# A shared network between attention and experts, and expert blocks that add into the output by gather and put

**Profiler page.** How to read it: one execution, slowest core, us unless ns; L and a number is a source line. 1 busy time by engine, 2 the same in 40 slices (tenths; PEclk the granted TensorE clock), 3 DMA queues, 4 the chain that set the end, 5 groups by cost and what they waited for, 6 DMA issues and landing times.

```text
span 1175.2 us, 31229 instructions
## 1 busy us (share of the span) xinstructions
PE 950.1 (81%) x10109; PEld 834.2 (71%) x10110; DVE 667.1 (57%) x1475; ACT 637.3 (54%) x1505; POOL 317.4 (27%) x440
## 2 busy tenths in 40 slices
PE   3676667777776666640999999999999998999997
PEld 2566666666565555520898998999899897888886
DVE  4788888888888888843333323323323332455455
ACT  2766666666666666620655555554554553544542
POOL 5234444444444444330000000000000002445443
PEclk9778787777788888855999999999999999999999
DMA  4333222233223222115211111111111112333333
GB/s 137 106 111 98 95 92 84 97 98 98 94 93 98 86 95 96 46 54 184 65 56 45 45 54 46 43 54 53 36 54 54 43 37 89 103 106 124 118 107 100
DMA packets 84089, 96.71 MB, mean 82 GB/s; under 512 B 9416, under 2 KB 77648, under 8 KB 84048
## 3 DMA queue, kind: packets, MB, share of 16 engines
q1 hardware_dynamic: 73296, 75.01, 20.1%
q0 software_dynamic: 6144, 16.79, 4.4%
q10 hardware_dynamic: 4608, 4.37, 1.2%
HBM read 60.74 MB, written 35.39 MB: 82 GB/s over the span
## 4 chain that ended last, share of the span: by engine, by line
PE 43%; DMA 4%; DVE 3%; issue 1%; SPq 1%; ACT 1%; ACTq 1%; POOL 0%; DVEq 0%; POOLq 0%
PE ps L82 14%; PE ps L84 14%; PE ps L83 14%; DMA xg<-xnt_dram 2%; PE ps L1119 1%; DMA out<-og 1%; DMA b_sb<-in_b 1%; DVE og L1083 1%; SPq L882 0%; DVE cg L1080 0%; DVE cg L1075 0%; ACTq L924 0%; SPq L867 0%; ACT a L966 0%; ACT a_h L972 0%
## 5 line engine op out<-in xcount | busy, mean ns | idle before, releaser
L943 ACT ACTIVATE a<-ps,b_sb 128x256 f32<-128x256 f32 x312 | 130.5, 472 | 159.1 <-PE ps L84 156.6
L402 ACT ACTIVATE p<-ps,mx 128x128 f32<-128x128 f32 x512 | 142.9, 390 | 120.0 <-DVE mx L483 120.0
L82 PE MATMUL ps<-xbt_h,w_h 128*128 128x256 f16 x624 | 171.0, 274 | 3.4 <-DVE xbt_l L1035 3.4
L83 PE MATMUL ps<-xbt_l,w_h 128*128 128x256 f16 x624 | 170.9, 274 | 0.0
L84 PE MATMUL ps<-xbt_h,w_l 128*128 128x256 f16 x624 | 170.8, 274 | 0.0
L82 PE MATMUL ps<-w_h,a_h 128*128 x624 | 170.1, 273 | 0.1
L83 PE MATMUL ps<-w_l,a_h 128*128 x624 | 170.1, 273 | 0.0
L84 PE MATMUL ps<-w_h,a_l 128*128 x624 | 170.1, 273 | 0.0
L908 POOL COPY ig<-pos_all 128x1 uint32 (+1 forms) x64 | 8.7, 178 | 515.3 <-DMA ydisp<-og 451.5
L1035 DVE TENSOR_TENSOR xbt_l<-ps,xbt_h 128x512 f16<-128x512 f32 x39 | 27.0, 692 | 207.9 <-ACT xbt_h L948 207.9
L1039 DVE TENSOR_TENSOR a_l<-a,a_h 128x2048 f16<-128x2048 f32 x39 | 89.4, 2293 | 83.8 <-ACT a_h L952 83.8
(11 more groups left out here) (193 smaller groups left out, 2894.4 us busy)
## 6 DMA issues: line engine op xcount, KB each, us to landing
stage<-in_w SPq DMA_DIRECT2D x32, 512.0 KB, 3.5
xb<-xdisp SPq DMA_DIRECT2D x39, 256.0 KB, 2.6
ydisp<-og SPq DMA_DIRECT2D x39, 256.0 KB, 2.2
xs<-in_x SPq DMA_DIRECT2D x32, 128.0 KB, 2.1
cs<-in_ctx SPq DMA_DIRECT2D x32, 128.0 KB, 2.1
xr<-in_x SPq DMA_DIRECT2D x32, 128.0 KB, 2.1
x_dram<-x SPq DMA_DIRECT2D x32, 128.0 KB, 3.4
xnt_dram<-xnt SPq DMA_DIRECT2D x32, 128.0 KB, 1.7
```

The lines of the kernel that those rows point to most:

```text
L82: eng.matmul(out, stationary[0], moving[0], start=start, stop=False)
L83: eng.matmul(out, stationary[0], moving[1], start=False, stop=False)
L402: ins = act.activation(p[par][:, n, :], ps[:, g, i * P:(i + 1) * P], ACT.Exp, bias=mx[par][:, n:n + 1])
L943: ins = act.activation(a32[:, f * R:(f + 1) * R], h_ps(f), ACT.Silu, scale=1 / WSCALE, bias=b1_sb[:, bass.ds(own_e * FB + f, 1)])
```

**Timings so far.**

| what | us |
|---|---|
| time, median of 3 (lowest to highest) | 1176.62 (1176.41 to 1178.31) |
| the profiled execution: its time, its span | 1177.05, 1175.2 |
| attention stage, until the POOL starts on the next one | to 537.55 |
| first matmul of the expert stage | 556.94 |
| busy PE / DVE / ACT / POOL | 950.1 / 667.1 / 637.3 / 317.4 |
| an attention block's split of a weight chunk: ACT, then DVE | 1.08, then 1.23 |
| a split of 128x2048 activations on DVE (a_l), in expert and shared stage | 2.29 |

**Computes.**

```python
x = x + tanh(g_xattn) * attention(layernorm(x), ctx)         # 16 heads, keys and values from ctx, per block of 128
z = layernorm(x)
probs = softmax(z @ Wg); vals, idx = top_k(probs, 2)
weights = vals / (sum(vals) + 1e-9)                          # cw[t, e]: zero but for the two experts of t
y[t, e] = silu(z @ W1[e] + b1[e]) @ W2[e] + b2[e]            # 256 -> 1024 -> 256
out = sum_e cw[t, e] * y[t, e] + 0.1 * (silu(z @ Ws1 + bs1) @ Ws2 + bs2)
x = x + tanh(g_ffn) * out
```

**Modification.** The stages' order becomes attention, shared network, experts, with the last two in one loop of 16 + 39 blocks.

- Attention scatters token numbers (4 bytes a row, tdisp) in place of rows; the rows are stored once, in order, to xrow, which gets one gate column for each expert.
- Attention splits 20 weight chunks in its first 20 blocks, 4 of the shared network and 16 of the experts; the other 16 expert chunks are split during the shared network's 16 blocks. The probabilities and their transposes live in the weight space that is still empty.
- A shared block adds its part to x2 and writes the output.
- An expert block loads its token list, gathers its rows from xrow (two indirect DMAs), and later gathers the tokens' output rows (two), adds the gated result and puts them back (two). The gather of block b waits for the put of block b-1, since a token may be in both. Token number 4096 in the unfilled places is skipped by the bounds check.

In the loops, j is the step, b the block that a part works on, and every engine goes through the steps in order.

```diff
 NSTEP = TOPK * T // R + E - 1
-NDUMMY = E
-ROWS = E * REGION + NDUMMY * R
+ROWS = E * REGION + R
+DX = D + E + 1
+NBLK = NG + NSTEP
+SCHUNK = 4
+EARLY = E * KB // 2 * 2
...
-    xdisp = nc.dram_tensor("xdisp", (ROWS, D), F32, kind="Internal").ap()
-    ydisp = nc.dram_tensor("ydisp", (NSTEP * R, D), F32, kind="Internal").ap()
+    xrow = nc.dram_tensor("xrow", (T + 1, DX), F32, kind="Internal").ap()
+    tdisp = nc.dram_tensor("tdisp", (ROWS, 1), U32, kind="Internal").ap()
...
                 b = t + 2
-                if live(b, NB):
+                if chunk_live(b, more):
                     sp.wait_ge(attn_w_ready, 1)
                     wait(sp, w_split[par], half(b, par))
-                    sp.dma_start(chunk_sb(stage[par][:], par), chunk_dram(b, par)).then_inc(w_staged[par], 16)
+                    sp.dma_start(v["chunk_sb"](stage[par][:], chunk_wide(b, par)), chunk_from(b, par)).then_inc(w_staged[par], 16)
                 b = t - 2
                 if live(b, NB):
                     wait(sp, x2_ready, b + 1)
                     sp.dma_start(v["x2_dram"][bass.ds(b * P, P), :], x2[par][:]).then_inc(x2_stored[par], 16)
+                    wait(sp, xn2_ready, b + 1)
+                    sp.dma_start(v["xrow"][bass.ds(b * P, P), 0:D], xn2[par][:]).then_inc(v["rows_stored"][par], 16)
                     wait(sp, xnt_ready, b + 1)
                     sp.dma_start(v["xnt_dram"][bass.ds(b * P, P), :],
                                  xnt[par][:].rearrange("p i n k -> p (i n k)")).then_inc(xnt_stored[par], 16)
-            steps(sp, FIRST, LO, HI, LAST, step)
+                if isinstance(t, int) and t == NB:
+                    for g in range(2):
+                        for i in range(GB):
+                            sp.wait_ge(xnt_stored[i], 16 * (g * GB + i) // 2 + 16)
+                            sp.dma_start(v["xg"][g][:, i, :],
+                                         v["xnt_dram"][(g * GB + i) * P:(g * GB + i + 1) * P, :]).then_inc(v["xg_loaded"][g], 16)
+            steps(sp, FIRST, LOOPS, LAST, step)
             for i in range(2):
                 sp.wait_ge(x2_stored[i], 16 * NB // 2)
                 sp.wait_ge(xnt_stored[i], 16 * NB // 2)
+                sp.wait_ge(v["rows_stored"][i], 16 * NB // 2)
...
                 b = t - 3
                 if live(b, NB):
-                    pool.wait_ge(xn2_ready, b + 1)
+                    wait(pool, scattered[1 - par], 32 * half(b, 1 - par))
+                    pool.tensor_copy(token[1 - par][:], token_no[:, bass.ds(b, 1)]).then_inc(token_ready, 1)
+                    pool.wait_ge(token_ready, b + 1)
                     wait_apart(pool, spare, pos_ready, b + 1)
                     for k in range(TOPK):
                         pool.indirect_dma_start(
-                            out=v["xdisp"], out_offset=bass.IndirectOffsetOnAxis(pos[1 - par][:, k:k + 1], 0),
-                            in_=xn2[1 - par][:], in_offset=None).then_inc(scattered[1 - par], 16)
-            steps(pool, FIRST, LO, HI, LAST, step)
+                            out=v["tdisp"], out_offset=bass.IndirectOffsetOnAxis(pos[1 - par][:, k:k + 1], 0),
+                            in_=token[1 - par][:], in_offset=None).then_inc(scattered[1 - par], 16)
+            steps(pool, FIRST, LOOPS, LAST, step)
             for i in range(2):
                 pool.wait_ge(scattered[i], 32 * NB // 2)
...
+            def tokens(b, tile, loaded):
+                row = sp.value_load(rowi[0:1, bass.ds(b - NG, 1)], min_val=0, max_val=ROWS - R)
+                sp.dma_start(tile[:], v["tdisp"][bass.ds(row, R), :].rearrange("(p i) o -> p (i o)", i=GB)).then_inc(loaded, 16)
...
+            def late_chunk(b, par):
+                wait(sp, w_split[par], half(b, par))
+                sp.dma_start(v["chunk_sb"](stage[par][:], par == 1), v["chunk_dram"](b + EARLY, par)).then_inc(w_staged[par], 16)
...
+                if is_shared(b, shared):
                     sp.wait_ge(y_ready, b + 1)
...
                     for i in range(GB):
                         sp.dma_start(v["out_rows"][bass.ds((b * GB + i) * P, P), :],
                                      og[1 - par][:, i, :]).then_inc(out_stored[1 - par], 16)
...
+                if isinstance(j, int) and j == 4:
+                    sp.wait_ge(gates_ready, 1)
+                    sp.dma_start(v["xrow"][0:T, D:DX].rearrange("(n p) e -> p n e", p=P), gdense[:]).then_inc(gates_stored, 16)
...
+                b = j + 4
+                if is_expert(b, shared):
+                    if not isinstance(b, int) or b >= NG + 2:
+                        sp.wait_ge(xb_loaded[par], 16 * GB * half(b - NG, par))
+                    tokens(b, tokg[par], tokg_loaded[par])
+                b = j
+                if is_expert(b, shared):
+                    if not isinstance(b, int) or b >= NG + 2:
+                        sp.wait_ge(y_put[par], 16 * GB * half(b - NG, par))
+                    tokens(b, toks[par], toks_loaded[par])
+                if isinstance(j, int) and j == NG:
+                    for i in range(2):
+                        sp.wait_ge(w_split[i], NG // 2)
+                    for e in range(E):
+                        sp.dma_start(b2_sb[:, e * D:(e + 1) * D],
+                                     v["b2"][e].partition_broadcast(P)).then_inc(v["expert_b_loaded"], 16)
+            steps(sp, FIRST, LOOPS, LAST, step)
...
+            def step(j, par, shared):
+                b = j - 1
+                if is_expert(b, shared):
+                    wait_apart(pool, spare, y_ready, b + 1)
+                    for i in range(GB):
+                        pool.indirect_dma_start(
+                            out=v["out_rows"], out_offset=bass.IndirectOffsetOnAxis(toks[1 - par][:, i:i + 1], 0),
+                            in_=og[1 - par][:, i, :], in_offset=None,
+                            bounds_check=T - 1, oob_is_err=False).then_inc(y_put[1 - par], 16)
+                b = j + 3
+                if is_expert(b, shared):
+                    wait(pool, xbt_mm, b - NG - 1)
+                    wait(pool, gcol_ready, b - NG - 1)
+                    wait_apart(pool, spare, tokg_loaded[1 - par], 16 * half(b - NG, 1 - par) + 16)
+                    for i in range(GB):
+                        pool.indirect_dma_start(
+                            out=xb[1 - par][:, i, :], out_offset=None, in_=v["xrow"],
+                            in_offset=bass.IndirectOffsetOnAxis(tokg[1 - par][:, i:i + 1], 0)).then_inc(xb_loaded[1 - par], 16)
+                b = j
+                if is_expert(b, shared):
+                    if isinstance(b, int) and b == NG:
+                        for i in range(2):
+                            pool.wait_ge(out_stored[i], 16 * GB * NG // 2)
+                    wait(pool, y_put[1 - par], 16 * GB * half(b - NG + 1, 1 - par))
+                    wait_apart(pool, spare, toks_loaded[par], 16 * half(b - NG, par) + 16)
+                    for i in range(GB):
+                        pool.indirect_dma_start(
+                            out=og[par][:, i, :], out_offset=None, in_=v["out_rows"],
+                            in_offset=bass.IndirectOffsetOnAxis(toks[par][:, i:i + 1], 0),
+                            bounds_check=T - 1, oob_is_err=False).then_inc(y_got[par], 16)
+            steps(pool, NG - 3, [LOOPS[1]], LAST, step)
...
+            def step(j, par, shared):
                 b = j + 1
-                if live(b, NSTEP):
-                    dve.wait_ge(xbt_hi, b + 1)
+                if is_expert(b, shared):
+                    dve.wait_ge(xbt_hi, b + 1 - NG)
                     dve.tensor_tensor(xbt[1][:], xbt_ps, xbt[0][:], ALU.subtract).then_inc(xbt_ready, 1)
                 b = j
-                if live(b, NSTEP):
+                if live(b, NBLK):
                     dve.wait_ge(a_hi, b + 1)
-                    dve.tensor_tensor(a[par][1][:], a32[:], a[par][0][:], ALU.subtract)\
-                       .then_inc(a_ready, 1)
+                    dve.tensor_tensor(a[par][1][:], a32[:], a[par][0][:], ALU.subtract).then_inc(a_ready, 1)
+                if is_shared(b, shared):
+                    dve.wait_ge(late_hi, b + 1)
+                    dve.scalar_tensor_tensor(out=v["chunk_part"](b + EARLY, par, 1), in0=stage[par][:], scalar=WSCALE,
+                                             in1=v["chunk_part"](b + EARLY, par, 0), op0=ALU.mult, op1=ALU.subtract)\
+                       .then_inc(w_split[par], 1)
                 b = j - 1
-                if live(b, NSTEP):
-                    own_e = dve.value_load(owni[0:1, bass.ds(b, 1)], min_val=0, max_val=E - 1)
+                if is_shared(b, shared):
                     dve.wait_ge(y_mm, b + 1)
-                    wait(dve, y_stored[1 - par], 16 * half(b, 1 - par))
-                    dve.scalar_tensor_tensor(out=ysb[1 - par][:], in0=y_ps(1 - par), scalar=1 / WSCALE,
```

(156 more changed lines are left out.)

478 lines of the change are left out of this document (192 added, 286 removed).

**Predicted.** The prediction took a 12.3 us put and gather cycle, above PE's 10.9, to bound the expert stage: chain start 718 us, 38 cycles and 7 us for the last put give 1192 us, 8 times in 10 between 1140 and 1228.

**After the run.** The edit cost 3.0% of the run time.

The kernel takes 1213.39 us (median of 4, 1208.50 to 1215.84) where the kernel before took 1176.51 us beside it: a ratio of 1.0305, 95% interval 1.0268 to 1.0341, so 3% slower. The profiled execution has a span of 1213.3 us.

The account below looks back on a forecast made before the run.

Parts of the forecast that it names:

- PE no longer bounds the expert blocks; a cycle of 12.3 us does: Expert stage: the put and gather cycle, 10.5 to 11.5 us plus about 1.3, takes 12.3 us against PE's 10.9.
- The terms inside: Expert cycle: wake 0.3 us, two puts 2.2, gap 0.3 to 0.8, row gathers 2.2, same gap, output gathers 1.25 and 3.0, adds 0.95.
- The gather waits for the put of the block before: Expert blocks: each output gather waits for the previous block's put; POOL issues six indirect DMAs in order, 1.25 us apart.
- The 2.29 us split on VectorE stretches an indirect DMA that POOL issues meanwhile, by about 1.3 us a cycle: Expert blocks: an issue overlapping the activation split took 2.55 instead of 0.95 us, so about 1.3 us is added per cycle.
- The wait before the first network shrinks from 19 to 6 us and attention loses 15 to 17 us, so the shared part starts at about 526 us: Attention's end: shorter wait before the next network; last 12 blocks each lose a split of 1.08 us ScalarE, 1.23 us VectorE.
- The shared network runs at PE's rate, 10.5 us a group, and the chain of the experts starts at 718 us: Shared stage: groups of 96 matmuls take 10.5 us; experts start at 695 us, the first expert add at about 718 us.
- 1192: Whole kernel: forecast time in us, from the chain's start at 718, 38 cycles of 12.3 and 7 for the last put.
- The last put costs 7 us: Kernel's end: 7 us for the last put, added after the 38 expert cycles.
- The prediction's sum for a kernel that PE paces: Expert stage, case not expected: 39 blocks of 10.9 us and a tail after 695 us would end near 1135 us.

**Why the prediction was right in its direction and wrong in its size.**

The main cause of the measured outcome: in the expert stage a loop through VectorE, POOL and the output in DRAM sets the pace, 12.35 us a block instead of the 10.9 us that PE needs. VectorE's add of a block releases its put, POOL issues the gather of the next block's output rows behind that put, and the next add waits for it. With this loop cut (puts to a scratch tensor, the output gather ahead of the put on POOL, a token list of its own for it), and every one of the six indirect DMAs per block kept, the blocks ran at PE's 10.9 us and the kernel took 1155.1 us, 58 us less. That variant puts its results elsewhere and leaves the expert part out of the output, so it isolates a cause and is no version to use.

The steps of the prediction:

- *PE no longer bounds the expert blocks; a cycle of 12.3 us does.* Measured: 12.35 us. The 38 cycles take 469 us where 467 were summed. The terms inside met less well: POOL's put starts 0.9 us after the add's end (median) where 0.3 had been put, while the gaps were all near 0.3 us, the low end, and the stretched issue costs 1.0 us a block (mean) where 1.3 had been put. These misses offset each other, so the closeness of the sum is in part luck.
- *The gather waits for the put of the block before.* The dependence was named wrongly in part. With that wait taken away alone (puts to a scratch tensor) a block still took 12.1 us and the kernel 1209.2 us (one execution). POOL's order still ties the blocks then: the gather stands behind a put that waits for the add. With the output gathers moved ahead of the puts as well, the kernel took 1247.3 us, as the token list, shared with the put of two blocks before, closed a longer loop; only with a list of its own for the gather did the pace fall. The sum had counted the issues in POOL's order, so its size held. No run kept the puts in the output and freed the rest. An estimate for it from the rows: 0.9 to the put, 1.3 to the second, 2.5 to its landing, 0.3, 1.3 to the second gather, 2.9 until the add and 0.9 for the add are 10.1 us, or some 11 with a stretched issue. Whether the change with its true output could run at PE's 10.9 us stays open.
- *The 2.29 us split on VectorE stretches an indirect DMA that POOL issues meanwhile, by about 1.3 us a cycle.* The stretch is shown: with the split cut to 64 of 2048 columns in the experts, all puts took 1.0 us, a block 11.12 us and the kernel 1171.7 us. That is 1.2 us a block less, of which the longer issues themselves are 1.0 (mean). Without the stretch the kernel would be about as fast as before (1176.5 us). From the first expert add on, all 36 indirect issues that began during this VectorE operation took 1.9 to 2.9 us and ended 0.86 to 0.91 us after it; in the kernel before, one that began during it ended 0.8 us after it. The Trainium skill, "SBUF — State Buffer", section "SBUF: two separate sides", has a rule of this kind: VectorE and GpSimd share a pair of ports as an exclusive lock, and whichever starts first keeps it for its whole instruction. For VectorE the page names operations in a two-port mode, and those with two SBUF inputs against a GpSimd operation that reads SBUF; GpSimd, locked out, cannot write the descriptors of its DMA. The trace agrees in kind: which of the two began first decides whether the issue is stretched. That the port is the cause is not shown, as no view shows it, nor which of the page's conditions this operation meets.
- *The wait before the first network shrinks from 19 to 6 us and attention loses 15 to 17 us, so the shared part starts at about 526 us.* Its first matmul is at 526.96 us, but both parts missed, in opposite ways. POOL's last issue of attention ended at 515.8 us instead of 530.0, 14.2 us sooner. Its first instruction of the next stage then came 11.1 us later where it had been 7.3, at 526.9 us, so only 10.4 us sooner than before; and PE began with it at once, not 6 us later. That the sum met is luck. PE worked at the lower clock until 532 us (granted clock 0.50 in 520 to 530 us, 1.00 from 540 on; a matmul every 0.21 us, then every 0.11), which cost another 2.5 us that the sum left out.
- *The shared network runs at PE's rate, 10.5 us a group, and the chain of the experts starts at 718 us.* This is the step that failed. The chain started at 736.3 us, 18 us late, nearly all of the 21 us by which 1192 missed 1213.4; the cycles give 2 us more and the end 1 us. The change puts eleven stores into step 4 of the shared network, nine of them of 8-byte pieces and one of 4096 pieces of 36 bytes. SyncE issued them for 12 us ahead of the next token load, and that load then landed after 7.75 us instead of 2.2. PE stood still for 15.7 us and lost 1.8 us more at a lower clock after it. The prediction had no term for these stores at all. It had none either for the 2.4 us by which the first add waited for the experts' output biases, which SyncE loads only at the first expert step. These losses and the 3 us of the start come to some 23 us; taken off 736.3 they leave about 713, so by this estimate 718 was 5 us too much for what it counted, which hid a part of the miss.
- *The last put costs 7 us.* Measured 7.8 us from the last add's start.

How much of the stall belongs to which store is shown only in part. With the null tokens filled by one store at the kernel's start the stall was 7.0 us and the kernel 9 us faster (1204.3 us). With the gate store cut to 128 pieces and the null tokens left it was 14.8 us (1209.9 us). The two overlap. Spreading the stores over four steps made the kernel slower (1221.7 us), since the loads behind even three of them took about 8 us to land. Why the pieces hold up the loads that long is argued from their order in time, and no view shows the queue inside. No run took away both kinds of stores.

With the loop cut and the null stores gone together the kernel took 1145.6 us: the gains add, ratio 0.973 to the kernel before. The prediction's sum for a kernel that PE paces was 1135; the stall of 7 us that is left and the 2.4 us for the biases are most of the difference.

**What to carry to other kernels.**

When a result is accumulated in memory block by block, write down the whole loop from one block's add to the next and compare it with the time of a block on the bounding engine; count every instruction that stands between on the in-order queue, also those that belong to other blocks. Removing a semaphore doesn't cut such a loop while the queue's order, or a buffer that both sides share, still closes it: three of the runs here fell into the next loop behind the one that was cut. And price each one-off group of small stores in a queue that also carries the loads of a running loop, by its issuing time and by the landing of what comes after it.

**What was not expected of the hardware.**

- A load of 128 KB that usually lands in 2.2 us took 7.8 to 8.3 us when it was issued right after stores of 8-byte or 36-byte pieces on the same queue, even after only three stores of 1 KB each; in other runs with the eleven stores it was up to 10.9 us.
- From the end of VectorE's add to the first put that waits for it POOL took 0.9 us (862.73 to 863.63), where 0.3 us had been counted. The gaps between the later issues were only 0.3 us, although waits stand there too.
- The 2.29 us VectorE operation held up only an indirect issue that began after it: all 36 such issues ended 0.86 to 0.91 us after the operation, and the 35 that had begun before it took the usual 1.0 us.
